# Middle layer of a graph network: the gather adds node rows to edge attributes already in the slots

**Profile.** How to read it: one execution, slowest core, us unless ns; L and a number is a source line. 1 busy time by engine, 2 the same in 40 slices (tenths; PEclk the granted TensorE clock), 3 DMA queues, 4 the chain that set the end, 5 groups by cost and what they waited for, 6 DMA issues and landing times. The chain is left out here.

```text
span 14562.1 us, 177010 instructions
## 1 busy us (share of the span) xinstructions
PE 6868.5 (47%) x25668; PEld 5271.0 (36%) x25669; DVE 5714.5 (39%) x22752; ACT 2067.5 (14%) x8101; POOL 6680.6 (46%) x7052
## 2 busy tenths in 40 slices
PE   3444444444464555555553333333345555555555
PEld 2333333333343344434443222222234444444444
DVE  7444444444693222222224333333342233233223
ACT  4222222222110000000000111111111111111112
POOL 1444444444323444444443555555534544554453
PEclk7555555555555555555555555555555555555556
DMA  6222122122461111111111111111112222222223
GB/s 93 63 64 63 61 65 64 61 64 64 136 215 34 34 35 35 35 34 35 35 35 30 38 38 38 39 38 38 38 21 55 54 52 52 52 53 53 51 52 33
DMA packets 441016, 782.84 MB, mean 54 GB/s; under 512 B 192009, under 2 KB 220329, under 8 KB 439854
## 3 DMA queue, kind: packets, MB, share of 16 engines
q1 hardware_dynamic: 209502, 487.65, 11.5%
q0 software_dynamic: 216064, 278.76, 9.2%
q10 hardware_dynamic: 14544, 8.74, 0.5%
HBM read 634.79 MB, written 139.85 MB: 53 GB/s over the span
## 5 line engine op out<-in xcount | busy, mean ns | idle before, releaser
L1194 POOL DMA_INDIRECT arena<-node_table,idx x3328 | 3146.3, 945 | 3145.2 <-PE banks L1139 2001.8
L1139 PE MATMUL banks<-arena,onehot 128*128 x7040 | 2352.9, 471 | 3407.8 <-DVE onehot L1092 1787.9
L1139 PEld LDWEIGHTS banks<-arena,onehot 128*128 128x128 f32 x7040 | 1755.8, 311 | 3914.7 <-issue 3659.7
L909 POOL DMA_INDIRECT sorted_edges<-arena,idx x1664 | 1612.2, 969 | 2013.5 <-DVE idx L791 1425.3
L1310 POOL DMA_INDIRECT arena<-node_table,arena x1760 | 1704.4, 968 | 1687.7 <-DMA arena<-sorted_edges 837.2
L854 PE MATMUL banks<-arena,onehot 128*128 x3520 | 1142.0, 432 | 2016.2 <-DVE onehot L803 1329.4
L1100 DVE TENSOR_TENSOR arena<-arena,banks 128x65 f32 (+1 forms) x3520 | 894.6, 254 | 2821.9 <-DMA target_plan<-plan_rows 1355.3
L854 PEld LDWEIGHTS banks<-arena,onehot 128*128 128x128 f32 x3520 | 879.9, 312 | 2270.6 <-issue 2265.5
L1281 PE MATMUL banks<-arena 128*64 128x65 f32 x3520 | 843.8, 343 | 1559.6 <-ACT arena L1297 1025.0
L1092 DVE TENSOR_SCALAR onehot<-iota_row,block_base,edge_tables 128x128 f32<-128x128 f32 x3520 | 1224.8, 349 | 650.5 <-issue 474.9
L1258 DVE TENSOR_TENSOR arena<-arena,banks 128x64 f32 x1760 | 389.5, 221 | 2218.1 <-DMA arena<-node_table,idx 1009.2
(11 more groups left out here) (284 smaller groups left out, 6239.7 us busy)
## 6 DMA issues: line engine op xcount, KB each, us to landing
arena<-sorted_edges SPq DMA_DIRECT2D x440, 524.0 KB, 3.4
arena<-in_attr_t SPq DMA_DIRECT2D x208, 512.0 KB
arena<-row_keys SPq DMA_DIRECT2D x110, 512.0 KB
arena<-in_attr_pairs SPq DMA_DIRECT2D x104, 512.0 KB
arena<-node_table,idx POOLq DMA_INDIRECT x3328
arena<-node_table,arena POOLq DMA_INDIRECT x1760
sorted_edges<-arena,idx POOLq DMA_INDIRECT x1664
node_table<-arena SPq DMA_DIRECT2D x3, 3136.0 KB, 12.6
```

The costliest lines, as they stand in the source:

```text
L909: nc.gpsimd.indirect_dma_start(m.sorted, bass.IndirectOffsetOnAxis(ap=m.idx[:, j % (4 * CH):j % (4 * CH) + 1], axis=0), m.out_ring[:, slot ...
L1139: nc.tensor.matmul(to, m.onehot[:, j % 4, :], rows, start=True, stop=True).then_inc(s["summed"], 1)
L1194: nc.gpsimd.indirect_dma_start(slot(j), None, m.table, bass.IndirectOffsetOnAxis(ap=m.idx[:, j:j + 1], axis=0)).then_inc(gathered[j % 32], 16)
```

**Starting point.**

| | before |
|---|---|
| time, median of 3 runs | 14567.6 us (14566.84 to 14568.02) |
| the profiled execution's own time | 14563.86 us |
| its span | 14562.1 us |
| PE busy | 6868.5 us (47%) |
| DVE busy | 5714.5 us (39%) |
| POOL busy | 6680.6 us (46%) |
| ACT busy | 2067.5 us (14%) |
| attribute loads of the changed pass, first to last issue | 7853.9 to 10734.8 us, 104 loads |
| DVE addition of the attributes | 365.0 us, 1,664 times, 219 ns each |

**Computes.**

```python
def _L2_gnn_ref(x, edge_index, edge_attr, W1, b1, W2, b2):
    src = edge_index[0]
    dst = edge_index[1]
    msg = jax.nn.relu(x[src] + edge_attr)
    agg = jax.ops.segment_sum(msg, dst, num_segments=x.shape[0])
    h = x + agg
    h = jax.nn.relu(h @ W1 + b1)
    return h @ W2 + b2
```

**Patch.** In the second pass the attribute chunk is loaded twice, into the attribute half and into the message slots. The gather is issued with an addition as the transfer's compute operation, so that it adds the table's rows to what lies in the slot; it waits for both loads. VectorE's addition is gone, and ScalarE's ReLU waits for the gather itself.

```diff
                     else:
-                        sp.dma_start(m.third_ring[:, 1, c * CH * D:(c + 1) * CH * D],
-                                     a["attr_t"][:, bass.ds(i * (RING * D) + c * (CH * D), CH * D)]).then_inc(attr_in[c], 16)
+                        for part in range(2):
+                            sp.dma_start(m.third_ring[:, part, c * CH * D:(c + 1) * CH * D],
+                                         a["attr_t"][:, bass.ds(i * (RING * D) + c * (CH * D), CH * D)]).then_inc(attr_in[c], 16)
...
-            def add_attr(i, j):
-                c = j // CH
-                dve.wait_ge(gathered[j % 32], i * (RING // 32 * 16) + j // 32 * 16 + 16)
-                if j % CH == 0:
-                    dve.wait_ge(attr_in[c], i * 16 + 16)
-                v.tensor_tensor(slot(j), slot(j), m.third_ring[:, 1, j * D:(j + 1) * D], ALU.add).then_inc(s["sum"], 1)
...
-                        if i is not None and layer == 2:
-                            add_attr(i, j)
...
-                        act.wait_ge(s["sum"], i * RING + j + 1 + 2 * CH)
+                        act.wait_ge(gathered[j % 32], i * (RING // 32 * 16) + j // 32 * 16 + 16)
...
                     if j % CH == 0:
                         pool.wait_ge(idx_in[j // CH], i * 16 + 16)
+                        if layer == 2:
+                            pool.wait_ge(attr_in[j // CH], i * 32 + 32)
...
                     nc.gpsimd.indirect_dma_start(slot(j), None, m.table,
-                                                 bass.IndirectOffsetOnAxis(ap=m.idx[:, j:j + 1], axis=0)
-                                                 ).then_inc(gathered[j % 32], 16)
+                                                 bass.IndirectOffsetOnAxis(ap=m.idx[:, j:j + 1], axis=0),
+                                                 compute_op=ALU.add if layer == 2 else ALU.bypass).then_inc(gathered[j % 32], 16)
```

**Outcome.** Change in run time: +1.0%.

| | before | after |
|---|---|---|
| time, median of 6 runs each | 14567.4 us (14562.39 to 14575.15) | 14715.14 us (14706.07 to 14721.93) |
| ratio, after to before | | 1.0101, 95% interval 1.0088 to 1.0114 |
| span of the profiled execution | 14562.1 us | 14719.4 us |
| POOL busy | 6680.6 us | 7891.9 us |
| DVE busy | 5714.5 us | 5540.9 us |

What follows compares the result with a forecast made beforehand. The prediction took a loop over chunks of 16 tiles (index load, 16 gathers, landing, steps) to bound the changed pass. Its terms, 14567.6 - 70 + 590 + 80, gave about 15,170 us, range 14,960 to 15,600.

Steps and rivals of the forecast that it cites:

- the pass is a loop of index load, 16 gathers, landing and steps: Changed pass: a loop over chunks of 16 tiles sets the pace, not VectorE or TensorE; 104 chunks of 27.4 to 27.7 us.
- the gathers land late: End of each chunk: ScalarE's burst of tiles comes 3.8 us after the last gather was issued, read as late landing.
- the attribute wait moves the first gather by 5 to 6.5 us and nothing hides it (+590 us): Chunk start: gathers wait for both 512 KB attribute loads, first gather 7.5 or 9 us after index load; 5.7 times 104.
- the addition inside the transfer costs 0.8 us per chunk: Gathers of the changed pass: adding in the transfer allows 0.8 us more to landing per chunk, +80 us; no row.
- GpSimd's issue made longer: Gathers of the changed pass: if the addition lengthened GpSimd's issue too, cost far larger, hence the range's long upper side.
- VectorE's addition is worth 70 us: Tile steps: 219 ns addition and handover go; only two or three per chunk are in the loop, -0.7 us each, -70 us.
- The direction: Whole kernel: slower by over 0.2% given 92%, within 0.2% 3%, faster by over 0.2% 5%.

**Why the prediction was wrong.**

**The main cause.** In the changed kernel GpSimd's own issue of the gathers bounds the pass. A gather with an addition takes 1.54 us of GpSimd and not 0.95, so gathers start 1.84 us apart and not 1.25: 16 of them are 29.5 us, where a chunk took 28.01 us before, 20 us of issue and the rest mostly idle GpSimd. (29.53 - 28.01) times 104 chunks is 158 us, and the kernel became 148 us slower (ratio 1.0101, 1.0088 to 1.0114). Without the second load and the wait for the attributes, the gather with an addition alone still gave ratio 1.0093 and chunks of 29.53 us; with a plain gather in the changed kernel and all else kept, the ratio was 1.0043.

**That the pass is a loop of index load, 16 gathers, landing and steps:** half right. The 27.4 us of one chunk and the idle GpSimd were read correctly (its 104 chunks in the 2,881 us from the first to the last attribute load are 103 distances, 28.0 us on average and not 27.4 to 27.7). Wrong was why the steps came late. The prediction let the gathers land late, 3.8 us after the last was issued. With VectorE's addition taken out of the kernel before, ScalarE followed the plain gathers one by one every 1.25 us, while VectorE stood still for 6 us. In the kernel before its queue took 700 ns for register operations that take 40, from some 5 us after a chunk's first gather until the last was out. What the next index load waited for was the steps' catching up, and that has slack in it.

**That the attribute wait moves the first gather by 5 to 6.5 us and nothing hides it (+590 us):** this is the step that failed, twice. The second load and the wait put alone into the kernel before moved the first gather by 4.1 us (6.56 after the index load against 2.50), somewhat under the estimate, but the chunk grew by 1.3 to 1.4 us and the kernel by 120 us (ratio 1.0082), since in the longer gap the steps catch up and the next chunk's load goes out early. And in the changed kernel the wait costs nothing that the runs can tell: the steps no longer lag, so the loads go out while GpSimd still has gathers of the chunk before to issue, and they land under them. Taking the second load and the wait out left the time where it was (1.0093, 1.0076 to 1.0110, against 1.0101).

**That the addition inside the transfer costs 0.8 us per chunk:** mis-sized, and put in the wrong place. The 0.8 us stood for a later landing; nothing was charged for GpSimd's issue, which takes 0.595 us more per gather, 9.5 us per chunk and 991 us in all. The prediction named this case, GpSimd's issue made longer, and expected it to make the time far larger. It did not, because some 8 us per chunk fell into idle time that went away with the lag: with gathers 1.84 us apart VectorE keeps up, and none of its register operations is slow. The kind of gather is not needed for this: with plain gathers held 2.03 us apart, by a fill of a buffer ahead of each, none of them was slow either, and chunks were 33.05 us.

**That VectorE's addition is worth 70 us:** right in direction and too small for the kernel before. Without it that kernel took 14480.67 us, 113 us less (ratio 0.9922). But in the changed kernel it is worth nothing: put back there, the ratio was 1.0093 and the chunk 29.54 us.

**The direction** was right, but for a reason that did not hold: +590 us were charged to a wait that is hidden, and none of the 9.5 us per chunk to GpSimd's issue. The costs do not add. Four kernels without VectorE's addition show it, as ratios to the kernel before, each good to about 0.0017: plain gather, one load and no wait 0.9922; plain gather with the second load and the wait 1.0043; gather with an addition, one load and no wait 1.0093; both, which is the change, 1.0101. Load and wait alone thus cost some 176 us, the gather with an addition alone some 249, and both together 261 and not 425. Either fills the same idle time.

**Left open:** why the steps lag while plain gathers are issued 1.25 us apart, and why VectorE's queue then slows to some 700 ns per instruction. In the changed pass it happened in every kernel with gathers 1.25 us apart and in none at 1.84 or 2.03. But the spacing alone does not decide: in the pass before, with gathers 1.25 us apart as well, the steps halt for up to 8.5 us while the register operations keep their 40 and 75 ns. What is contended was not isolated. The Trainium skill, page "SBUF — State Buffer", section "Who interferes with whom", tells of a port pair that VectorE and GpSimd share and one of them holds for a whole instruction. Here VectorE's additions and comparisons keep their 219, 346 and 284 ns in the pass, and it is register and semaphore instructions of the queue that are slow, which such a lock would not by itself explain. SyncE's queue shows it as well: in the kernel before, a move for the attribute load takes 29 ns at the median and 728 at most, after the change 167 at most.

**What to carry to other kernels.**

An engine that is idle part of the time can still be the bound of the next version: compare its busy time plus the fixed gap per instruction (here 16 times 1.84 us) with the present period before putting work on it. A wait found in a loop can be hidden once another engine has work queued beyond it, as here, and it is paid in full only where the loop has no slack; costs that fill the same idle time are not to be added up. When an engine waits with "issue" ahead of it and all its inputs are there, look at its queue instructions: a register operation of 708 ns in place of 40 says that the dependency chain one has drawn is not what sets the time.

**What the runs showed of the hardware that was not expected.**

- A gather of 128 rows of 256 bytes with an addition: 1541 ns of GpSimd against 946, 1.84 us apart against 1.25, 144 packets against 32.
- Its landing is not late: at the start of the pass the first ReLU begins 3.2 us after the first gather (7870.75 to 7873.93).
- In the changed pass VectorE's queue falls from 40 to some 700 ns per register operation, and a step from 0.6 to 5.6 us, from some 5 us after the first of 16 plain gathers 1.25 us apart; at 1.84 and 2.03 us between gathers not one of about 1,600 such instructions per line is slow. In the pass before, also with gathers 1.25 us apart, steps halt without slow register operations (at most 79 and 40 ns).
- In slices of 5 us with two loads of 512 KB beside the gathers, DMA moved up to 233 GB/s.
